# Third attention of a small transformer: queries and keys projected already transposed, rotary halves swapped by ScalarE's copies, scores placed between the output products

## The chip, the cores and the metric

The kernel runs on one core of a Trainium2 chip. A core has five engines that work side by side and meet through semaphores: TensorE (PE, matrix products, from SBUF into the eight PSUM banks; PEld is its weight loads), VectorE (DVE), ScalarE (ACT), GpSimd (POOL, which reaches SBUF alone) and SyncE (SP, which issues the transfers here). The metric is the device time of one execution in microseconds, the median of several.

## The reference, cut to what matters

Four blocks follow one another on x of [4, 256, 256]: a quantised cross attention, a mixture of experts, a latent cross attention, and a block of grouped attention with experts. The change lies in the grouped attention, the third attention of the kernel:

```python
h = _rmsnorm(hidden_states, ln1_w)
q = (h @ Wq).reshape(B, S, NH, HD)        # NH = 32 heads of HD = 128
k = (h @ Wk).reshape(B, S, KVH, HD)       # KVH = 4
v = (h @ Wv).reshape(B, S, KVH, HD)
q = _rope(q, pos)                         # [x1*cos - x2*sin, x1*sin + x2*cos]
k = _rope(k, pos)                         # x1, x2: lower and upper half of a head
scores = einsum(q, k) / sqrt(HD)          # each key head serves 8 query heads
attn = softmax(causal(scores))
x = resid + einsum(attn, v) @ Wo
```

## The kernel before, in words

B = 4 batches of S = 256 tokens, 4 key heads: the stage runs through 16 groups n, one batch and one key head with its 8 query heads each; batches are the inner loop, so every fourth group takes new weights (`renew`, `edge`). The order on every engine is written out by hand; there is no scheduler. `pipelined` calls `begin`, then `step(cur, nxt)` fifteen times, then `finish`: while group `cur` is turned, attended and multiplied with the output weights, group `nxt` is projected and scored.

Every product is made in three matmuls of rounded fp32 (`split3`, lines 84 to 86: high by high, high by low, low by high), so each operand exists as a `_hi` (ACT copies and rounds it) and a `_lo` (DVE subtracts the rounded one from the exact one).

One group before:
- PE, `project` (line 1763): six pieces, two token tiles by `CHUNKS` of 256 (key and value), 512 and 512 columns (four heads each). Tokens come out on the partitions. Between them `turn_probs` (line 1783) transposes the probabilities of `cur`.
- ACT, `copied` (line 1576), brings each piece from its bank to `qkv` in SBUF. DVE, `roped_tile` (line 1652), multiplies a whole tile of nine heads (1152 columns) by the cosines into `roped` (1657), half of it by the sines into `rot` (1659) and adds (1662); POOL, `rotate` (1551), makes the other half of `rot`.
- PE, `attend` (1794), four pairs of heads, then `output` (1823), four times 12 matmuls into bank 7 (`Y`).
- PE, `turn_key` and `turn_heads` (1810, 1819), 2 + 16 transposes of roped tiles into banks 0 and 1, each batch of which ACT (1601, 1605) rounds to `T_hi` and DVE (1679, 1684) takes to `T_lo`; `scores` (1834) for two heads at a time follow.
- DVE, `maxima` (masked maxima, line 91), `inverse` (1691); ACT, `exps` (1612); POOL, `normalise` (1547). `residual` (1726) adds `Y` to x and frees bank 7; `keep_values` (1716) splits the values.
- POOL also makes the low parts of new weights, `gpsimd_weights` (1406) and `wo_low` (1541), every fourth group.

The last group of the second attention already projects group 0 (`grouped.project`, `grouped.copied`, `grouped.roped`).

## Time and profile before

| | |
|---|---|
| median of 3 runs | 1324.17 us (1323.37 to 1324.56) |
| profiled execution, its own time | 1326.67 us |
| its span, first to last instruction | 1324.9 us |
| PE busy | 1198.4 us (90%) |
| DVE busy | 915.2 us (69%) |
| ACT busy | 734.6 us (55%) |
| POOL busy | 483.5 us (36%) |
| granted PE clock, mean | 0.960 |

The table gives sums over all stages. A busy PE isn't PE at its peak, since matmuls overlap: the distance between two starts says what one costs. Rows further down are in order of time: the start, the duration (of all instructions merged in the row, "x4"), the engine, the line of the kernel, the operation, what is written and read, the shape, and in brackets how long the engine sat idle before it and what ended that.

### The profile page before, as it was taken

How to read it: one execution, taken by the hardware profiler on the slowest of the kernel's cores; microseconds unless marked ns; L12 is line 12 of the kernel's file. 1: busy time of each engine (PE TensorE's matmuls, PEld its weight loads, DVE VectorE, ACT ScalarE, POOL GpSimd, SP SyncE). 2: the span in 40 equal slices, each digit the busy share in tenths (PEclk: the TensorE clock that was granted, in tenths of full speed). 3: DMA queues.
4: the chain of work that ended last, by engine and by line, in shares of the span. 5: the costliest groups of instructions: out<-in, count | busy, mean ns of one | idle time of the engine just before them, and what ended most of it. 6: DMA issues, size and time to landing. Idle time of an engine off the chain costs nothing. (4 is left out here: it accounts for less than half of the span.)

```text
span 1324.9 us, 22217 instructions
## 1 busy us (share of the span) xinstructions
PE 1198.4 (90%) x7996; PEld 1037.7 (78%) x7998; DVE 915.2 (69%) x2502; ACT 734.6 (55%) x1825; POOL 483.5 (36%) x674
## 2 busy tenths in 40 slices
PE   4788479999699999799989998998996899999998
PEld 3666358888578887699889898988995788888887
DVE  7799755745567787788888887787885544454444
ACT  2588343333398888576655666766556333333332
POOL 0655231221175444444543535455332122222221
PEclk9899679999699999899999999999999899999999
DMA  7000011220200000000100010000001333323231
GB/s 292 1 1 2 29 57 52 80 80 28 82 16 27 1 1 1 32 1 1 41 33 1 1 41 33 1 1 0 1 1 33 104 111 112 106 103 105 107 110 60
DMA packets 19004, 62.76 MB, mean 47 GB/s; under 512 B 2888, under 2 KB 4552, under 8 KB 17360
## 3 DMA queue, kind: packets, MB, share of 16 engines
q1 hardware_dynamic: 18896, 61.36, 13.3%
q8 instruction: 64, 1.05, 0.3%
q14 instruction: 44, 0.36, 0.1%
HBM read 60.13 MB, written 1.21 MB: 46 GB/s over the span
## 5 line engine op out<-in xcount | busy, mean ns | idle before, releaser
L1052 POOL TENSOR_TENSOR f_w_lo<-f_stage,f_w_hi 128x768 fp32r<-128x768 f32 x49 | 90.9, 1856 | 328.2 <-ACT f_w_hi L1078 328.2
L1547 POOL TENSOR_TENSOR ga_prob<-ga_prob,ga_rinv 128x128 f32<-128x128 f32 (+1 forms) x256 | 120.5, 508 | 179.6 <-DVE ga_rinv L1691 179.6
L84 PE MATMUL bank<-f_h_hi,f_w_hi 128*128 128x512 f32 x392 | 156.2, 398 | 0.0
L86 PE MATMUL bank<-f_h_hi,f_w_lo 128*128 128x512 f32 x392 | 155.8, 398 | 0.0
L1116 ACT ACTIVATE f_act_hi<-bank 128x512 fp32r<-128x512 f32 x98 | 58.6, 598 | 174.5 <-DVE bank L1216 174.5
L85 PE MATMUL bank<-f_h_lo,f_w_hi 128*128 128x512 f32 x392 | 155.3, 396 | 0.0
L1212 DVE TENSOR_TENSOR f_silu_weighted<-bank,f_wb 128x512 f32<-128x512 f32 x96 | 66.3, 691 | 118.8 <-ACT bank L1108 118.7
L84 PE MATMUL bank<-f_w_hi,f_act_hi 128*128 128x256 f32 x392 | 111.1, 283 | 4.8 <-DVE f_act_lo L1218 4.8
L1612 ACT ACTIVATE ga_prob<-ga_prob,ga_nmax 128x128 f32<-128x128 f32 (+1 forms) x256 | 112.6, 448 | 1.5 <-DVE ga_nmax L91 1.5
L1218 DVE TENSOR_TENSOR f_act_lo<-bank,f_act_hi 128x512 fp32r<-128x512 f32 x98 | 67.8, 692 | 65.2 <-ACT f_act_hi L1116 65.2
L86 PE MATMUL bank<-f_w_hi,f_act_lo 128*128 128x256 f32 x392 | 111.4, 284 | 0.0
L85 PE MATMUL bank<-f_w_lo,f_act_hi 128*128 128x256 f32 x392 | 111.2, 284 | 0.0
L1108 ACT ACTIVATE bank<-bank 128x512 f32<-128x512 f32 x96 | 55.9, 583 | 85.5 <-PE bank L86 85.4
L2019 POOL TENSOR_TENSOR la_prob<-la_prob,la_rinv 128x512 f32<-128x512 f32 x64 | 66.1, 1043 | 62.6 <-DVE la_rinv L2129 62.6
L86 PEld LDWEIGHTS bank<-f_h_hi,f_w_lo 128*128 128x128 f32 x392 | 74.2, 189 | 17.3
L85 PEld LDWEIGHTS bank<-f_h_lo,f_w_hi 128*128 128x128 f32 x392 | 75.0, 191 | 13.6
L84 PEld LDWEIGHTS bank<-f_h_hi,f_w_hi 128*128 128x128 f32 x392 | 75.0, 191 | 13.1
L84 PE MATMUL bank<-ga_T_hi 128*128 128x256 f32 x256 | 76.6, 299 | 8.8 <-DVE ga_T_lo L1684 8.8
L84 PEld LDWEIGHTS bank<-f_w_hi,f_act_hi 128*128 128x128 f32 x392 | 75.0, 191 | 10.7 <-DVE f_act_lo L1218 6.7
L1668 DVE TENSOR_TENSOR ga_pT_lo<-bank,ga_pT_hi 128x384 fp32r<-128x384 f32 x128 | 63.7, 551 | 23.2 <-ACT ga_pT_hi L1591 23.2
L91 DVE CUSTOM_DVE_ANT_0 ga_prob<-bank,ga_causal 128x128 f32<-128x128 f32 (+1 forms) x256 | 78.4, 349 | 0.0
L85 PEld LDWEIGHTS bank<-f_w_lo,f_act_hi 128*128 128x128 f32 x392 | 74.8, 191 | 3.9
(338 smaller groups left out, 3782.4 us busy)
## 6 DMA issues: line engine op xcount, KB each, us to landing
f_wb<-f_w_rows SPq DMA_DIRECT2D x40, 512.0 KB, 4.2
f_stage<-in_f_weights SPq DMA_DIRECT2D x49, 384.0 KB, 3.1
ga_stage_w<-in_ga_w SPq DMA_DIRECT2D x4, 1280.0 KB, 5.6
ga_stage_wo<-in_ga_wo SPq DMA_DIRECT2D x4, 1024.0 KB, 4.8
la_wo<-in_la_wo SPq DMA_DIRECT2D x1, 2048.0 KB, 14.9
x<-in_x SPq DMA_DIRECT2D x1, 1024.0 KB, 4.9
la_ctxT<-in_ctxT SPq DMA_DIRECT2D x1, 1024.0 KB, 7.3
qa_mask<-in_mask SPq DMA_DIRECT2D x1, 1024.0 KB, 11.0
```

What stands on the lines that cost most here:

```text
L84: pe.matmul(out, ah, bh, start=start, stop=False, skip_group_check=True)
L85: pe.matmul(out, ah, bl, start=False, stop=False, skip_group_check=True)
L86: return pe.matmul(out, al, bh, start=False, stop=stop, skip_group_check=True)
L91: return dve.tensor_tensor_reduce(out, scores, mask, -1.0, LARGE, ALU.add, ALU.min, nmax)
L1052: pool.tensor_tensor(w_lo[j][:], stage[j][:], w_hi[j][:].bitcast(F32), ALU.subtract).then_inc(s_lo, 1)
L1116: act.activation(act_hi[c][:], UP[c][:], ACT.Copy).then_inc(s_ahi, 1)
L1212: dve.tensor_tensor(sgw[:], GATE[c][:], wb[r % NWB][:, c * CH:(c + 1) * CH], ALU.mult).then_inc(s_sgw, 1)
L1218: dve.tensor_tensor(act_lo[c][:], UP[c][:], act_hi[c][:].bitcast(F32), ALU.subtract).then_inc(s_alo, 1)
L1547: pool.tensor_tensor(prob[:, h, cols], prob[:, h, cols], rinv[:, h, t:t + 1].broadcast_to([P, cols.stop - cols.start]), ALU.mult).then_inc ...
L1612: act.activation(prob[:, h, cols], prob[:, h, cols], ACT.Exp, scale=-1.0, bias=nmax[:, h, t:t + 1], accum_out=rsum[:, h, t:t + 1]).then_in ...
L1668: dve.tensor_tensor(pT_lo[:, h, :], TURNED[h][:, 0:S + P], pT_hi[:, h, :].bitcast(F32), ALU.subtract).then_inc(s_pTl, 1)
L2019: pool.tensor_tensor(prob[:, u], prob[:, u], rinv[:, u, :].unsqueeze(2).broadcast_to([P, 2, S]), ALU.mult).then_inc(s_prob, 1)
```

## The change

Queries and keys are projected with the weights as the stationary operand, so that heads come out with their 128 dimensions on the partitions and the 256 tokens along the columns: what the scores need, without transposes. The rotation then needs the two halves of a head swapped across partitions 0 to 63 and 64 to 127. ACT does this while it copies out of the bank (two copies of 64 partitions for each piece); POOL multiplies the swapped heads by the sines in place, DVE multiplies the bank by the cosines and later adds. There are five pieces instead of six: the key with the values, then four pairs of heads. The values still come with tokens on the partitions, 128 columns to a matmul, straight from the bank into `val_hi` (ACT) and `val_lo` (DVE), which are now kept for two groups. `T_hi` and `T_lo` are made from `roped` in SBUF. The first three heads' scores stand between the four output products, the scores' banks are 4, 5, 6, 4, 5, 7, 6, 7 instead of 4 to 7 twice, and the attend's are 1, 2, 3, 0.

```diff
-TURNS = [(), (0, 1), (2, 3), (4, 5), (6,), (7,)]
+TURNS = [(), (0, 1), (2, 3), (4, 5), (6, 7)]
+PIECES = 5
+CHUNK_OF = (0, 1, 1, 2, 2)
...
-    qkv = put("qkv", [P, 2, QKV])
-    val_hi, val_lo = put("val_hi", [P, 2, HD], F32R), put("val_lo", [P, 2, HD], F32R)
+    swap = put("swap", [P, NR, S])
+    val_hi, val_lo = put("val_hi", [P, 2, 2, HD], F32R), put("val_lo", [P, 2, 2, HD], F32R)
...
+    SCORE = [bank[i] for i in (4, 5, 6, 4, 5, 7, 6, 7)]
+    OUT = [bank[i] for i in (1, 2, 3, 0)]
+    def piece(tile, m):
+        return tile[:, REP:, :] if m == 0 else tile[:, 2 * m - 2:2 * m, :]
...
+        def sines(n):
+            for m in range(PIECES):
+                pool.wait_ge(s_sw, 2 * (PIECES * n + m + 1))
+                pool.tensor_tensor(piece(swap, m), piece(swap, m), table(sin, m), ALU.mult).then_inc(s_sin, 1)
...
+    def swapped(act, m, n=0):
+        act.wait_ge(s_q, PIECES * n + m + 1)
+        src, dst = piece_view(n, m), piece(swap, m)
+        for to, frm in ((slice(0, HD // 2), slice(HD // 2, HD)), (slice(HD // 2, HD), slice(0, HD // 2))):
+            act.activation(dst[to], src[frm], ACT.Copy).then_inc(s_sw, 1)
         if m == 0:
-            wait_from_one(act, s_val, 2 * n)
-        act.activation(qkv[:, t, lo:lo + w], piece_bank(n, m)[:, 0:w], ACT.Copy).then_inc(s_qc, 1)
+            act.activation(val_hi[:, n % 2], piece_bank(n, 0)[:, S:].rearrange("p (t d) -> p t d", t=2),
+                           ACT.Copy).then_inc(s_vh, 1)
...
+    def cosine(dve, m, n=0):
         dve.wait_ge(s_const, 64)
+        dve.wait_ge(s_sw, 2 * (PIECES * n + m + 1))
+        if m == 0:
+            dve.wait_ge(s_vh, n + 1)
+        dve.tensor_tensor(piece(roped, m), piece_view(n, m), table(cos, m), ALU.mult).then_inc(s_cos, 1)
...
+        def roped_sum(n, m):
+            dve.wait_ge(s_sin, PIECES * n + m + 1)
+            dve.wait_ge(s_cos, PIECES * n + m + 1)
+            dve.tensor_tensor(piece(roped, m), piece(roped, m), piece(swap, m), ALU.add).then_inc(s_rope, 1)
+
+        def low(n, m):
+            dve.wait_ge(s_Th, PIECES * n + m + 1)
+            dve.scalar_tensor_tensor(piece(T_lo, m), piece(roped, m), SCALE if m else 1.0, piece(T_hi, m).bitcast(F32),
                                      ALU.mult, ALU.subtract).then_inc(s_Tl, 1)
...
+            maxima(nxt.n, (2, 3))
+            residual(cur.n, cur.inner)
+            maxima(nxt.n, range(4, REP))
...
+        rows = slice(nxt.inner * S, (nxt.inner + 1) * S)
+        heads = (REP,) if m == 0 else (2 * m - 2, 2 * m - 1)
+        for j, h in enumerate(heads):
+            for k in range(KD):
+                cols = slice(h * HD, (h + 1) * HD)
+                last = split3(pe, piece_bank(n, m)[:, j * S:(j + 1) * S], (w_hi[:, k, cols], w_lo[:, k, cols]),
+                              (h_hi[:, k, rows], h_lo[:, k, rows]), k == 0, k == KD - 1)
+        if m == 0:
+            for t in range(2):
+                rows = tokens(2 * nxt.inner + t)
+                cols = slice(NR * HD, (NR + 1) * HD)
+                for k in range(KD):
+                    last = split3(pe, piece_bank(n, m)[:, S + t * HD:S + (t + 1) * HD],
+                                  (h_hi[:, k, rows], h_lo[:, k, rows]),
+                                  (w_hi[:, k, cols], w_lo[:, k, cols]), k == 0, k == KD - 1)
...
-        def turn_key(n):
-            for t in range(2):
-                pe.wait_ge(s_rope, 2 * n + t + 1)
-                last = pe.transpose(bank[0][:, t * P:(t + 1) * P], roped[:, t, REP, :], env.ident[:])
...
-                if h == 3:
+                if h == 5:
                     wait_from_one(pe, s_add, n)
-                if h >= 4:
-                    pe.wait_ge(s_max, 2 * (REP * n + h - 4) + 2)
-                pe.wait_ge(s_Tl, 5 * n + 2 + h // 2)
+                if h in (3, 4, 6, 7):
+                    pe.wait_ge(s_max, 2 * (REP * n + {3: 0, 4: 1, 6: 2, 7: 5}[h]) + 2)
+                pe.wait_ge(s_Tl, PIECES * n + 2 + h // 2)
...
-            attend(cur.n, lambda p: p < 2 and pe.wait_ge(s_qc, 2 * NCH * nxt.n + 2 * NCH - 1 + p))
+            attend(cur.n, lambda p: pe.wait_ge(s_cos, PIECES * nxt.n + p + 2))
             pe.wait_ge(s_wolo, cur.outer + 1)
-            output(cur.n, 0)
-            output(cur.n, 1)
-            scored(nxt.n, lambda i: output(cur.n, i))
+            for i in range(4):
+                output(cur.n, i)
+                if i < 3:
+                    scores(nxt.n, (i,))
+            scores(nxt.n, range(3, REP))
```

DVE, a step of the third attention from the first pT_lo on, before (`ga_` marks the stage's tiles, `ga_oT_lo` the low part of the attend's result, `x<-bank,x` the residual):

```order
L1668 TENSOR_TENSOR ga_pT_lo<-bank,ga_pT_hi 128x384 x4
L1657 TENSOR_TENSOR ga_roped<-ga_qkv,ga_cos 128x1152
L1659 TENSOR_TENSOR ga_rot<-ga_qkv,ga_sin 128x9x64
L1662 TENSOR_TENSOR ga_roped<-ga_roped,ga_rot 128x1152
L1668 TENSOR_TENSOR ga_pT_lo<-bank,ga_pT_hi 128x384 x4
L1674 TENSOR_TENSOR ga_oT_lo<-bank,ga_oT_hi 128x512 x2
L1657 TENSOR_TENSOR ga_roped<-ga_qkv,ga_cos 128x1152
L1659 TENSOR_TENSOR ga_rot<-ga_qkv,ga_sin 128x9x64
L1662 TENSOR_TENSOR ga_roped<-ga_roped,ga_rot 128x1152
L1674 TENSOR_TENSOR ga_oT_lo<-bank,ga_oT_hi 128x512 x2
```

DVE, the same step in the changed kernel, from the last pieces' cosines on:

```order
L1675 TENSOR_TENSOR ga_pT_lo<-bank,ga_pT_hi 128x384 x2
L1687 TENSOR_TENSOR ga_roped<-ga_roped,ga_swap 128x256
L1666 TENSOR_TENSOR ga_roped<-bank,ga_cos 128x512
L1675 TENSOR_TENSOR ga_pT_lo<-bank,ga_pT_hi 128x384 x2
L1687 TENSOR_TENSOR ga_roped<-ga_roped,ga_swap 128x512
L1681 TENSOR_TENSOR ga_oT_lo<-bank,ga_oT_hi 128x512
L1687 TENSOR_TENSOR ga_roped<-ga_roped,ga_swap 128x512
L1691 SCALAR_TENSOR_TENSOR ga_T_lo<-ga_roped,ga_T_hi 128x256
L1691 SCALAR_TENSOR_TENSOR ga_T_lo<-ga_roped,ga_T_hi 128x512
L1681 TENSOR_TENSOR ga_oT_lo<-bank,ga_oT_hi 128x512
```

The whole tiles' sums that stood ahead of the later pT_lo are gone; in front of the last two pT_lo stands the key's sum alone, and the pairs' sums alternate with oT_lo and T_lo behind them.

PE, a batch of transposes between two heads' scores, before (`ga_roped` against the identity is a transpose, `ga_T` the scores):

```order
L86 MATMUL bank<-ga_T_hi,ga_T_lo 128x256
L1819 MATMUL bank<-ident,ga_roped 128x128 x4
L84 MATMUL bank<-ga_T_hi 128x256
L85 MATMUL bank<-ga_T_lo,ga_T_hi 128x256
L86 MATMUL bank<-ga_T_hi,ga_T_lo 128x256
```

PE, the end of an output product, one head's scores and the start of the next output product in the changed kernel:

```order
L86 MATMUL bank<-ga_wo_hi,ga_oT_lo 128x256
L84 MATMUL bank<-ga_T_hi 128x256
L85 MATMUL bank<-ga_T_lo,ga_T_hi 128x256
L86 MATMUL bank<-ga_T_hi,ga_T_lo 128x256
L84 MATMUL bank<-ga_T_hi 128x256
L85 MATMUL bank<-ga_T_lo,ga_T_hi 128x256
L86 MATMUL bank<-ga_T_hi,ga_T_lo 128x256
L84 MATMUL bank<-ga_wo_hi,ga_oT_hi 128x256
```

The transposes between the scores are gone, and six matmuls of one head stand where the next output product followed before.

## Rows read from the trace of the kernel before

**Rows 1.** Stretches: from:to and length, busy time (x instructions), granted clock, DMA.
```profile
586.00:1017.00 431.00, 409.51 (x2923) 377.59 (x2922) 344.16 (x982) 278.50 (x828) 191.34 (x280) 0.99 0.04 12
```

**Rows 2.** Order of time, DVE: the residual adds of some groups.
```profile
613.76 0.69 DVE L1726 TENSOR_TENSOR x<-bank,x 128x512 f32<-128x512 f32 x1
...
642.78 0.69 DVE L1726 TENSOR_TENSOR x<-bank,x 128x512 f32<-128x512 f32 x1
...
670.65 0.69 DVE L1726 TENSOR_TENSOR x<-bank,x 128x512 f32<-128x512 f32 x1
...
703.75 0.69 DVE L1726 TENSOR_TENSOR x<-bank,x 128x512 f32<-128x512 f32 x1
...
788.50 0.69 DVE L1726 TENSOR_TENSOR x<-bank,x 128x512 f32<-128x512 f32 x1
...
820.06 0.69 DVE L1726 TENSOR_TENSOR x<-bank,x 128x512 f32<-128x512 f32 x1
```

**Rows 3.** Order of time, PE, the ordinary group between 699 and 728.
```profile
704.98 0.60 PE L1819 MATMUL bank<-ident,ga_roped 128*128 128x128 f32 x4
705.34 0.36 PE L84 MATMUL bank<-ga_T_hi 128*128 128x256 f32 x1
...
709.32 0.36 PE L84 MATMUL bank<-ga_T_hi 128*128 128x256 f32 x1 [0.45 <-DVE ga_T_lo L1684]
...
710.83 0.28 PE L84 MATMUL bank<-ga_w_hi,ga_h_hi 128*128 128x256 f32 x1
...
711.53 0.39 PE L84 MATMUL bank<-ga_w_hi,ga_h_hi 128*128 128x512 f32 x1
...
720.35 0.48 PE L84 MATMUL bank<-ga_pT_hi,ga_val_hi 128*128 128x512 f32 x1
```

**Rows 4.** Waits from 614 to 958: waiter, awaited, us in total, times, longest.
```profile
PE bank L84 <- DVE ga_pT_lo L1668: 6.7, 3, 2.3
...
PE bank L1810 <- DVE ga_roped L1662: 2.7, 3, 0.9
```

**Rows 5.** Order of time, POOL and DVE, around the output weights and in a quiet group.
```profile
682.50 4.59 POOL L1541 TENSOR_TENSOR ga_wo_lo<-ga_stage_wo,ga_wo_hi 128x2048 fp32r<-128x2048 f32 x1
...
685.74 2.56 DVE L1657 TENSOR_TENSOR ga_roped<-ga_qkv,ga_cos 128x1152 f32<-128x1152 f32 x1
...
709.88 5.63 POOL L1547 TENSOR_TENSOR ga_prob<-ga_prob,ga_rinv 128x128 f32<-128x128 f32 x12 [0.33 <-DVE ga_rinv L1691]
715.84 1.42 POOL L1557 TENSOR_TENSOR ga_rot<-ga_qkv,ga_sin 128x576 f32<-128x576 f32 x1 [0.33 <-ACT ga_qkv L1581]
...
717.12 1.36 DVE L1657 TENSOR_TENSOR ga_roped<-ga_qkv,ga_cos 128x1152 f32<-128x1152 f32 x1
```

**Rows 6.** Order of time, PE: products of 128 columns in earlier stages.
```profile
64.39 0.34 PE L598 MATMUL bank<-qa_ident_r,qa_qd 128*128 128x128 f32 x2
64.56 0.33 PE L598 MATMUL bank<-qa_ident_r,qa_kd 128*128 128x128 f32 x2
...
167.20 2.08 PE L804 MATMUL bank<-la_key_w,la_kvcT 64*128 64x128 f32 x16
```

**Rows 7.** Order of time, DVE: instructions back to back.
```profile
720.46 1.94 DVE L1668 TENSOR_TENSOR ga_pT_lo<-bank,ga_pT_hi 128x384 fp32r<-128x384 f32 x4
...
727.31 1.28 DVE L1674 TENSOR_TENSOR ga_oT_lo<-bank,ga_oT_hi 128x512 fp32r<-128x512 f32 x2
```

**Rows 8.** Order of time, ACT: two heads' exponentials; a copy and two pT copies.
```profile
711.86 0.40 ACT L1612 ACTIVATE ga_prob<-ga_prob,ga_nmax 128x128 f32<-128x128 f32 x1
...
712.74 0.40 ACT L1612 ACTIVATE ga_prob<-ga_prob,ga_nmax 128x128 f32<-128x128 f32 x1
...
715.17 0.60 ACT L1581 ACTIVATE ga_qkv<-bank 128x512 f32<-128x512 f32 x1
715.66 0.87 ACT L1591 ACTIVATE ga_pT_hi<-bank 128x384 fp32r<-128x384 f32 x2
```

**Rows 9.** Order of time, PE: the first transposes of the stage.
```profile
550.57 0.66 PE L1810 MATMUL bank<-ident,ga_roped 128*128 128x128 f32 x2 [4.69 <-issue]
```

More of the change, by code:

```diff
@@ L1527, in grouped_attention, with piece_bank, piece_view, table @@
     TURNED = [bank[4 + h % 4] for h in range(REP)]
+    SCORE = [bank[i] for i in (4, 5, 6, 4, 5, 7, 6, 7)]
+    OUT = [bank[i] for i in (1, 2, 3, 0)]
+    def piece(tile, m):
+        return tile[:, REP:, :] if m == 0 else tile[:, 2 * m - 2:2 * m, :]
+    def piece_bank(n, m):
+        return bank[m % 4] if n else bank[m % 2]
+    def piece_view(n, m):
+        v = piece_bank(n, m)[:].rearrange("p (h n) -> p h n", h=2)
+        return v[:, 0:1, :] if m == 0 else v
+    def table(v, m, rows=slice(0, P)):
+        return v[rows].unsqueeze(1).broadcast_to([rows.stop - rows.start, 1 if m == 0 else 2, S])
     def sync(sp):
@@ L1569, in gpsimd @@
         pool.wait_ge(s_const, 64)
-        rotate(0)
+        sines(0)
         ahead.gpsimd_rstd(pool, B - 1)
@@ L1591, in pT_copy, with outputs, high @@
             act.activation(pT_hi[:, h, :], TURNED[h][:, 0:S + P], ACT.Copy).then_inc(s_pTh, 1)
[L1593 to L1594 removed]
+        def outputs(n, pairs):
+            for p in pairs:
                 act.wait_ge(s_o, 4 * n + p + 1)
[L1596 removed]
+                act.activation(oT_hi[:, 2 * p:2 * p + 2, :], OUT[p][:].rearrange("p (h n) -> p h n", h=2),
                                ACT.Copy).then_inc(s_oh, 1)
[L1599 to L1606 removed]
+        def high(n, m):
+            act.wait_ge(s_rope, PIECES * n + m + 1)
+            act.activation(piece(T_hi, m), piece(roped, m), ACT.Copy, scale=SCALE if m else 1.0).then_inc(s_Th, 1)
         def exps(n, heads):
@@ L1728, in begin @@
         def begin(first):
-            def between():
-                keep_values(0)
-                ahead.vector_normalise(dve, B - 1)
+            for m in range(3):
+                roped_sum(0, m)
+            for m in range(3):
+                low(0, m)
             ahead.vector_stats(dve, B - 1)
-            scored(0, between)
+            maxima(0, (0,))
+            for m in (3, 4):
+                roped_sum(0, m)
+            for m in (3, 4):
+                low(0, m)
+            maxima(0, (1, 2))
+            ahead.vector_normalise(dve, B - 1)
+            maxima(0, range(3, REP))
+            inverse(0, REP - 2)
+            inverse(0, REP - 1)
         def step(cur, nxt, edge, renew):
@@ L1738, in step @@
                 ahead.vector_lo(dve, B - 1, bank[3])
-            pT_low(cur.n, range(0, 4))
-            roped_tile(dve, 0, nxt.n)
-            pT_low(cur.n, range(4, REP))
-            outputs_low(cur.n, (0, 1))
-            roped_tile(dve, 1, nxt.n)
-            outputs_low(cur.n, (2, 3))
-            def between():
-                residual(cur.n, cur.inner)
-                keep_values(nxt.n)
-            scored(nxt.n, between)
+            for m in range(PIECES):
+                cosine(dve, m, nxt.n)
+                pT_low(cur.n, TURNS[m])
+                if m == 3:
+                    roped_sum(nxt.n, 0)
+            roped_sum(nxt.n, 1)
+            outputs_low(cur.n, (0,))
+            roped_sum(nxt.n, 2)
+            low(nxt.n, 0)
+            low(nxt.n, 1)
+            outputs_low(cur.n, (1,))
+            roped_sum(nxt.n, 3)
+            low(nxt.n, 2)
+            outputs_low(cur.n, (2,))
+            roped_sum(nxt.n, 4)
+            outputs_low(cur.n, (3,))
+            maxima(nxt.n, (0,))
+            low(nxt.n, 3)
+            maxima(nxt.n, (1,))
+            low(nxt.n, 4)
+            maxima(nxt.n, (2, 3))
+            residual(cur.n, cur.inner)
+            maxima(nxt.n, range(4, REP))
+            inverse(nxt.n, REP - 2)
+            inverse(nxt.n, REP - 1)
         def finish(last):
@@ L1868, in step @@
                 ahead.tensor_turn(pe, B - 1, bank[3])
-            for m in range(2 * NCH):
+            for m in range(PIECES):
                 project(pe, nxt, m)
@@ L2110, in rotate @@
             def rotate(n, tiles=(0, 1)):
-                for t in tiles if n < B * NG else ():
+                for t in tiles:
+                    if n == B * NG:
+                        grouped.cosine(dve, t)
+                        continue
                     dve.wait_ge(s_qc, 2 * n + t + 1)
```

184 lines of the change are left out of this document (52 added, 132 removed).

## The prediction

> **What bounds the kernel now.** I read the busy time by stretch first, then TensorE's (PE's) order of time inside one group, then the waits. The changed stage is the third attention, 16 groups from the transpose of 550.57 [rows 9] to about 1017. From 586 to 1017 PE is busy 409.5 of 431 us at a granted clock of 0.99, the full one of its two levels (2.4 GHz) [rows 1]; VectorE (DVE), ScalarE (ACT) and GpSimd (POOL) all have room there. So what counts is PE's work, and PE's waits.
>
> The residual adds mark the groups: 613.76, 642.78, 670.65, 703.75 [rows 2], distances of 29.02, 27.87 and 33.10 us. The pattern has a period of four: 29.02 for the group in which POOL splits the next weights, 27.87 for the next, 33.10 for the one after POOL has split the next output weights, 27.87 for the ordinary one. Such a cycle costs 117.9 us and comes three times; in the second its long distance is 820.06 - 788.50 = 31.56 [rows 2]. In an ordinary group PE waits once, 0.45 us [rows 3], so it holds 27.3 us of PE work. The longer groups are waits of PE for DVE [rows 4]: 6.7 us in three of them for an attend whose pT_lo was late, 2.7 in three for the key's transpose. DVE was late because its roped sum stood in line ahead of those pT_lo and waited for POOL, which was busy 4.59 us with the output weights [rows 5].
>
> **The change, PE's work per ordinary group.** Taken out: 18 transposes of roped heads. Four take 705.34 - 704.98 = 0.36 us [rows 3], 0.09 each, so 18 x 0.09 = 1.6 us, and the matmul behind each batch starts slowly (about 0.1 twice): 1.8 in all. Projections before, with the 24 turns of probabilities between them: 720.35 - 710.83 = 9.52 [rows 3]; less 24 x 0.09 that is 7.3 us. A matmul of 256 columns takes (711.53 - 710.83)/6 = 0.117 there [rows 3]. After: the nine heads are 54 matmuls of 256 columns, 54 x 0.12 = 6.5, and the values 12 matmuls of only 128 columns. No row has a rounded-fp32 product that narrow. The nearest is a rounded-fp32 transpose of 128 columns, two in 64.56 - 64.39 = 0.17, 0.085 each; far on the other side is a plain fp32 product of 128 columns, 16 in pairs in 2.08 us, 0.26 a pair [rows 6]. Half of a 256-column step would be 0.06. I take 0.085, because type and width agree: 1.0 us, with bounds 0.7 and 3.1. Projections come to 7.5, and PE's work to 27.3 - 1.8 + 0.2 = 25.7 us.
>
> **New waits of PE, by laying the new order out.** Time 0 is the first projection of a group. Prices are distances between starts: DVE 0.60 for 512 columns and 0.47 for 384 [rows 7], about 0.34 for 256; ACT 0.49 for 512 and 0.38 for 384 [rows 8], 0.27 for 256, 0.88 for a head's exponentials [rows 8]; POOL 0.93 a head [rows 5] and, scaled from 576 columns in 1.42 [rows 5], 1.27 for 512.
> - ACT now makes two half copies for each one: 4 x 2 x 0.49 + 3 x 0.27 = 4.7 us instead of 4 x 0.49 + 2 x 0.27 = 2.5. A piece costs ACT 0.98 + 0.75 = 1.73 with its two pT copies, PE 12 x 0.12 + 6 x 0.09 = 2.0, so ACT keeps up: last swap at 10.6, last pT_hi at 11.4. The copies land beside PE's projections and cost nothing there; that cover is gone if a half copy took over 0.65.
> - POOL: normalise ends about 3.8 after time 0 (the last exponentials end at 1.9, then 0.93 a head), the five sines run behind the swaps and end at 11.9. The sums need them at 10.1 and from 12.2 on: hidden.
> - DVE: last pT_lo 12.2; sum 1 12.8; oT_lo 0 13.4; sum 2 14.0; key and first heads' T_lo 15.0; oT_lo 1 15.6; sum 3, T_lo 2, oT_lo 2 17.4; sum 4, oT_lo 3 18.7. The key's sum is made earlier, between pT_lo 5 and the last cosine.
> - PE: projections and turns end at 9.9 (7.5 + 24 x 0.09, rounded up for the slow first matmul behind turns), attends 14.2 (the columns of 36 matmuls of 256), output 0 15.65 (12 matmuls), scores 0 16.4 (6), output 1 17.8, scores 1 18.5, output 2 20.0, scores 2 20.7, output 3 22.15, scores 3 22.9, scores 4 23.6. Each needed part is ready 0.6 us or more ahead. So the scores really fill the old gap at the T_lo wait [rows 3].
> - Then a wait that is new: scores 5 go into bank 7, where the output product stands until the residual has read it. On DVE the residual stands behind maxima 3, and these wait for scores 3, which drain by 23.05: 23.05 + 0.05 + 0.63 (two maxima and an inverse, by columns) + 0.69 (the residual's own duration [rows 2]) = 24.4, so PE stands 0.9. Scores 7 wait for maxima 5: 0.15. Queued behind the residual on DVE are the maxima of heads 4 to 7, and behind those ACT's last exponentials, which end just as the next swap could start.
>
> The group becomes 25.7 + 1.05 + 0.15 for handovers = 26.9 us, 1.0 less than 27.87.
>
> **The long groups.** attend and pT_lo no longer stand behind a sum that needs POOL; only the key's sum still does. In the group with the weights, POOL's 7 us stand ahead of normalise; the turns get each head about a microsecond ahead of need: 27.0. In the next two groups the sines start at 8.3 to 8.5 (behind late normalise, then behind the 4.59 of the output weights), and end at 14 to 15. There sums 1 and 2 meet running sines. What that costs the trace shows: a DVE product of two SBUF operands began at 685.74 while POOL was in its 4.59 us from 682.50, and took 2.56 us where it else takes 1.36 [rows 5]; it ran only when POOL was through. So I let each of the two sums wait for the end of the sine in progress: the chain to scores 0 is 1.7 late, less 0.6 of slack, 1.1 us, so 28.0 each. The Trainium skill, page "SBUF — State Buffer", section "Who interferes with whom", says that a DVE instruction with two SBUF inputs and a GpSimd one that reads SBUF exclude one another for the whole instruction; the rows agree with it; since T_lo and the sums all have two SBUF operands here, while T_lo read a bank before, it speaks against this change. Without it the two groups would be 26.9 and the sum 6.6 us better.
>
> Four groups: 26.9 + 27.0 + 28.0 + 28.0 = 109.9 instead of 117.9, 8.0 less; with the cycle that had 31.56, 6.4. Three cycles: 22.4. Two ordinary groups more: 2.0. The first group: PE sat 4.69 us for the roped tile there [rows 9]; sums in pieces and a residual that stands ahead of them start the scores some 4 to 5 us sooner, but the split of the output weights then falls on the layer norm on DVE, and ACT enters the next projections late. Bounds 0 and 4, I take 2. The end: 0.4. **Sum: 22.4 + 2.0 + 2 + 0.4 = 26.8 us.**
>
> The profiled execution took 1326.67 us (span 1324.9); less 26.8 that is 1299.9. It lies 2.5 above the median of 1324.17, so the median becomes 1297.4, and I say 1297.
>
> **Rivals.**
> - *The narrow value products are dear (slower).* If the 12 products of 128 columns cost as plain fp32, 0.26 [rows 6], a group gains 12 x 0.175 = 2.1 us, in PE's own work and at its first piece, from which ACT and DVE are timed. 16 groups: 33.6 - 26.8 = 6.8 us slower, 1331. It decides from 0.085 + 26.8/(16 x 12) = 0.225 each. For it: every product of this type in the trace has 256 columns or more. Against: the transposes of 128 columns at 0.085. Chance 0.10.
> - *DVE's chain has no slack.* The sums and T_lo wait for POOL in ordinary groups too, since sine 4 ends only 0.3 us ahead of sum 1. A sine is 1.27, less the slack 0.6, and some of it recurs at the next sum: about 1.0 a group, 16 us: 1313. Chance 0.16.
> - *The new waits don't appear.* Then a group is PE's 25.7, four of them with nothing lost at the weights 103; 14.9 x 3 - 1.6 + 2 x 2.2 + 4 = 51: 1273. Against it stands bank 7, which the order itself forces. With half of it, 1283. Chance 0.10.
> - *My forecast*, 1288 to 1307: 0.62. A remainder of 0.02 is split.
>
> **How the numbers follow.** The range reaches from half the third rival to beyond the second, whose end is one more half microsecond a group (16 x 0.4 = 6): 1280 to 1319. It leaves out the slow values and the full third rival, under 2 in 10. About 0.2% (2.6 us) is what a measurement here can tell from no change. Faster: the forecast, the second and third rival, less a small part of the second: 0.85. Slower: the first rival, 0.10. The same: 0.05, between.
>
> **What would show it.** Right: residual adds 26.9 apart in ordinary groups, one PE wait of about 0.9 for the residual ahead of scores 5; the groups behind the weight splits at 28; value products 0.085 apart; ACT's half copies 0.49 apart; a sum on DVE lengthened only where a sine runs. Wrong: products of 128 columns over 0.2 apart; PE waiting at output 0 or scores 0 in every group; PE waiting for turns because normalise is late; a clock below 0.95 in the stage.

## The result, and the profile after

The changed kernel takes 1313.89 us (median of 4 runs, 1313.43 to 1315.07) against 1324.37 for the kernel before beside it: a ratio of 0.9923, with a 95% interval of 0.9906 to 0.9940. That is 10.5 us less. 1297 was forecast, 27 us less. The profiled execution has a span of 1312.1 us (1324.9 before) and a mean granted clock of 0.957 (0.960 before). Two executions of experiments further down, one of e3's five (4615.79 us) and one of e9's six (2293.36 us), took far longer than the others of the same kernel and stand in none of the ratios.

The stage is measured from PE's first projection of group 0 to the last residual add. In what follows `pT_lo` is the low part of the turned probabilities, `oT_lo` (the output remainder) that of the attend's result, `T_lo` that of the roped heads; a sine is one of POOL's five products with the sines, and a sum is DVE's addition of such a product to the one with the cosines. First PE's order of time in the changed kernel: five first projections of a group, and the last add on DVE.

```profile
527.20 0.28 PE L84 MATMUL bank<-ga_h_hi,ga_w_hi 128*128 128x256 f32 x1
...
594.82 0.28 PE L84 MATMUL bank<-ga_h_hi,ga_w_hi 128*128 128x256 f32 x1
...
676.84 0.28 PE L84 MATMUL bank<-ga_h_hi,ga_w_hi 128*128 128x256 f32 x1
...
708.41 0.28 PE L84 MATMUL bank<-ga_h_hi,ga_w_hi 128*128 128x256 f32 x1
...
962.10 0.28 PE L84 MATMUL bank<-ga_h_hi,ga_w_hi 128*128 128x256 f32 x1
```

```profile
1003.87 0.69 DVE L1710 TENSOR_TENSOR x<-bank,x 128x512 f32<-128x512 f32 x1 [4.38 <-PE bank L86]
```

The whole is 1003.87 - 527.20 = 476.7 us. Before, the same marks stand at 529.58 and 1016.57, 487.0 us. So the stage gave 10.3 us, as much as the medians did; the two profiles also differ by 2.4 us ahead of the stage, where the work is the same. Split by such marks (a group lasts from its first projection to the next group's; a cycle is the pattern of four of [rows 2]):

| stretch | before | after | gain | forecast |
|---|---|---|---|---|
| start: groups 0 and 1 projected | 63.39 | 67.62 | -4.2 | 2 |
| one group between | 27.87 | 27.43 | 0.4 | 1.0 |
| three cycles, 12 groups | 352.02 | 339.86 | 12.2 | 22.4 |
| last group, to the last add | 43.71 | 41.77 | 1.9 | 1.4 |
| sum | 486.99 | 476.67 | 10.3 | 26.8 |

A cycle, 117.9 us before, is now 27.25 (the weights are split), 27.35, 31.57 (after the output weights) and 27.23: 113.4 in place of the 109.9 forecast. So three of the four kinds of group came out near the forecast, one didn't, and the start lost time. The waits of PE in the stage after the change (waiter, awaited, us in total, times, longest), to be held against [rows 4]:

```profile
PE bank L84 <- DVE x L1710: 10.3, 15, 0.7
PE bank L84 <- DVE ga_pT_lo L1675: 7.3, 3, 2.5
PE bank L84 <- DVE ga_nmax L91: 6.0, 2, 5.8
PE bank L84 <- DVE ga_T_lo L1691: 3.8, 1, 3.8
PE bank L1805 <- DVE ga_pT_lo L1675: 1.2, 1, 1.2
```

The first is the new wait for the residual, in each of 15 steps. The second is the old one of [rows 4], three times, undiminished (6.7 before): a roped sum still stands in its way. The third and fourth belong to the start.

**An ordinary group**, on PE, to be held against [rows 3]: the wait ahead of the scores of head 5, the key, the values, the first pair, its turns, the second pair, the first attend.

```profile
705.88 0.38 PE L84 MATMUL bank<-ga_T_hi 128*128 128x256 f32 x1 [0.69 <-DVE x L1710]
...
708.41 0.28 PE L84 MATMUL bank<-ga_h_hi,ga_w_hi 128*128 128x256 f32 x1
...
709.12 0.22 PE L84 MATMUL bank<-ga_w_hi,ga_h_hi 128*128 128x128 f32 x1
709.18 0.27 PE L85 MATMUL bank<-ga_w_lo,ga_h_hi 128*128 128x128 f32 x1
709.29 0.28 PE L86 MATMUL bank<-ga_w_hi,ga_h_lo 128*128 128x128 f32 x1
709.40 0.28 PE L84 MATMUL bank<-ga_w_hi,ga_h_hi 128*128 128x128 f32 x1
...
710.41 0.33 PE L84 MATMUL bank<-ga_h_hi,ga_w_hi 128*128 128x256 f32 x1
711.88 0.82 PE L1805 MATMUL bank<-ident,ga_prob 128*128 128x128 f32 x6
712.46 0.36 PE L84 MATMUL bank<-ga_h_hi,ga_w_hi 128*128 128x256 f32 x1
...
718.74 0.48 PE L84 MATMUL bank<-ga_pT_hi,ga_val_hi 128*128 128x512 f32 x1
```

The twelve value products take 710.41 - 709.12 = 1.29 us, 0.11 each from start to start. Projections with turns end 718.74 - 708.41 = 10.33 after the group's start (9.9 was laid out).

**The group after the output weights**: POOL, DVE and PE, each in order of time.

```profile
680.79 4.60 POOL L1559 TENSOR_TENSOR ga_wo_lo<-ga_stage_wo,ga_wo_hi 128x2048 fp32r<-128x2048 f32 x1
685.34 5.73 POOL L1572 TENSOR_TENSOR ga_swap<-ga_swap,ga_sin 128x256 f32<-128x256 f32 x5
```

```profile
688.58 2.77 DVE L1687 TENSOR_TENSOR ga_roped<-ga_roped,ga_swap 128x256 f32<-128x256 f32 x1
691.27 0.68 DVE L1666 TENSOR_TENSOR ga_roped<-bank,ga_cos 128x512 f32<-128x512 f32 x1
691.88 1.01 DVE L1675 TENSOR_TENSOR ga_pT_lo<-bank,ga_pT_hi 128x384 fp32r<-128x384 f32 x2
```

```profile
693.03 0.47 PE L84 MATMUL bank<-ga_pT_hi,ga_val_hi 128*128 128x512 f32 x1 [2.44 <-DVE ga_pT_lo L1675]
...
694.23 0.55 PE L84 MATMUL bank<-ga_wo_hi,ga_oT_hi 128*128 128x256 f32 x1
694.58 0.42 PE L85 MATMUL bank<-ga_wo_lo,ga_oT_hi 128*128 128x256 f32 x1
```

The output weights make POOL late, so its five sine products run without a pause from 685.34 to 691.07. DVE's sum of the key, for which the first of these is enough, was issued at 688.58, as the fourth sine had just begun, and ended at 691.35, just behind the fifth and last. Behind it in DVE's queue stand the last cosine and the last two pT_lo, and for these PE waits 2.44 us; from 694.23 on its matmuls of 256 columns start 0.21 us apart in place of 0.12, the lower of the two clocks (1.2 GHz; granted 0.50 from 694.2 to 697.5). Together that is nearly all of the 4.2 us by which this group exceeds its neighbours.

**The start**: POOL, DVE and PE.

```profile
554.36 4.55 POOL L1559 TENSOR_TENSOR ga_wo_lo<-ga_stage_wo,ga_wo_hi 128x2048 fp32r<-128x2048 f32 x1 [3.21 <-ACT ga_wo_hi L1603]
```

```profile
555.28 4.20 DVE L1448 TENSOR_SCALAR x<-x,ga_moments,ga_rstd 128x256 f32<-128x256 f32 x2
```

```profile
562.20 0.58 PE L84 MATMUL bank<-ga_T_hi 128*128 128x256 f32 x1 [5.82 <-DVE ga_nmax L91]
```

The two normalising instructions of DVE took 0.73 us before the change and 4.20 now, since they meet POOL's low part of the output weights. Before, POOL was through at 557.70 and they came behind it:

```profile
553.14 4.56 POOL L1541 TENSOR_TENSOR ga_wo_lo<-ga_stage_wo,ga_wo_hi 128x2048 fp32r<-128x2048 f32 x1
```

```profile
558.23 0.73 DVE L1446 TENSOR_SCALAR x<-x,ga_moments,ga_rstd 128x256 f32<-128x256 f32 x2
```

Now the maxima behind them are late, and PE stands 5.82 us. The granted clock of the stretches 527 to 565, 565 to 595 and 595 to 986 is 0.86, 0.90 and 0.99 (before: 0.91, 1.00 and 0.99).

### The profile page after: what moved, and what is told of

Its sections match the earlier page's. It is cut to its first block and busy times, and to the rows that moved or that the text cites. A ratio compares the mean times of both kernels' runs of the same rounds, so it can differ in the third digit from the quotient of the medians.

```text
span 1312.1 us, 22872 instructions
## 1 busy us (share of the span) xinstructions
PE 1185.8 (90%) x8188; PEld 1046.0 (80%) x8190; DVE 890.7 (68%) x2550; ACT 793.6 (60%) x1905; POOL 524.8 (40%) x722
## 5 line engine op out<-in xcount | busy, mean ns | idle before, releaser
L1572 POOL TENSOR_TENSOR ga_swap<-ga_swap,ga_sin 128x512 f32<-128x512 f32 (+1 forms) x80 | 93.9, 1188 | 32.1 <-ACT ga_swap L1594 32.1
L1594 ACT ACTIVATE ga_swap<-bank 64x512 f32<-64x512 f32 (+1 forms) x160 | 88.0, 550 | 21.0 <-PE bank L86 17.7
L91 DVE CUSTOM_DVE_ANT_0 ga_prob<-bank,ga_causal 128x128 f32<-128x128 f32 (+1 forms) x256 | 80.5, 351 | 28.6 <-PE bank L86 28.6
L1666 DVE TENSOR_TENSOR ga_roped<-bank,ga_cos 128x512 f32<-128x512 f32 (+1 forms) x80 | 51.0, 637 | 68.3 <-ACT ga_swap L1594 35.0
L84 PE MATMUL bank<-ga_T_hi 128*128 128x256 f32 x256 | 77.5, 303 | 20.4 <-DVE x L1710 10.3
L84 PE MATMUL bank<-ga_h_hi,ga_w_hi 128*128 128x256 f32 x288 | 87.1, 302 | 0.0
```

Of the source, the lines that this page charges most:

```text
L84: pe.matmul(out, ah, bh, start=start, stop=False, skip_group_check=True)
L91: return dve.tensor_tensor_reduce(out, scores, mask, -1.0, LARGE, ALU.add, ALU.min, nmax)
L1572: pool.tensor_tensor(piece(swap, m), piece(swap, m), table(sin, m), ALU.mult).then_inc(s_sin, 1)
L1594: act.activation(dst[to], src[frm], ACT.Copy).then_inc(s_sw, 1)
```

## The experiments

Each changes one thing in the changed kernel, unless it says otherwise. "Three groups" are those after new output weights.

**e1: the key's sum behind the last pT_lo.**

```diff
                 pT_low(cur.n, TURNS[m])
-                if m == 3:
-                    roped_sum(nxt.n, 0)
+            roped_sum(nxt.n, 0)
             roped_sum(nxt.n, 1)
```

> The changed kernel with one edit: VectorE's sum of the roped key stands behind the last remainder of the turned probabilities, no longer between the sixth and the fourth cosine product. Theory: in the three groups that follow a new output weight this sum is what holds the last two remainders back (2.77 us where 0.42 is its usual time, and TensorE waits 2.44 us for them, then runs some 3 us at the lower clock). With the sum out of the way the wait goes: the three groups fall from 31.3 to 31.6 us to 27.4 to 28.5, in all 9 to 12.5 us, so 1301 to 1305 us. Rival: the sines are late anyway, so whatever VectorE does next waits as long (the first output product for its remainder, the first scores for the key): the groups keep 30.5 us or more, at most 3 us in all, 1311 to 1314 us. Ordinary groups: 27.2 by both; slower there, if the key's later sum is late for the first scores.

Measured: 1307.95 us, ratio 0.9872 (0.9856 to 0.9887), above the 1301 to 1305 expected. The three groups fell to 28.6 us each, the others rose by 0.2 to 27.4. DVE and PE in such a group:

```profile
691.52 1.01 DVE L1675 TENSOR_TENSOR ga_pT_lo<-bank,ga_pT_hi 128x384 fp32r<-128x384 f32 x2
692.45 1.25 DVE L1687 TENSOR_TENSOR ga_roped<-ga_roped,ga_swap 128x256 f32<-128x256 f32 x2
```

```profile
692.68 0.47 PE L84 MATMUL bank<-ga_pT_hi,ga_val_hi 128*128 128x512 f32 x1 [0.38 <-DVE ga_pT_lo L1675]
...
694.44 0.36 PE L84 MATMUL bank<-ga_wo_hi,ga_oT_hi 128*128 128x256 f32 x1 [0.47 <-DVE ga_oT_lo L1681]
```

pT_lo now runs while POOL is in its sines, at its usual 0.5 us each: it reads a bank and one SBUF operand. The sums come when the sines end anyway. The 2.44 us are gone but for 0.38; 0.47 came back at the output remainder, and the clock didn't fall. So the place of that one sum was worth 3 us in each of three groups. It isn't free: 0.2 us in every other group, which is why the whole gained 6 us and not 9.

**e2: seven eighths of the output weights' low part left out, from the second key head on.**

```diff
-            pool.tensor_tensor(wo_lo[:], stage_wo[:], wo_hi[:].bitcast(F32), ALU.subtract).then_inc(s_wolo, 1)
+            part = slice(0, REP) if g == 0 else slice(0, 1)
+            pool.tensor_tensor(wo_lo[:, part, :], stage_wo[:, part, :], wo_hi[:, part, :].bitcast(F32),
+                               ALU.subtract).then_inc(s_wolo, 1)
```

> The changed kernel, but GpSimd makes the remainder of the output weight in full only for the first key head; for the other three it makes one eighth of it (256 of 2048 columns), so that seven eighths of that product are left out and the output weight's remainder is stale. Theory: the 4.6 us of this one instruction on GpSimd's queue are why the five sine products after it end at +14 us of the group, and why the key's sum stands still: without them the three groups take 27.3 to 28 us instead of 31.3 to 31.6, in all 10 to 12.5 us, 1301 to 1304 us; the first group stays at 30.46. Rival: ScalarE's copy of the output weight (1.90 us ahead of the swaps) makes the swaps late, and the sines with them: then the three groups keep 30 us or more, 1309 to 1314 us.

Measured: 1304.36 us, ratio 0.9845 (0.9829 to 0.9860), 0.4 us above the span expected. The three groups take 28.05 us; the start keeps its length (67.8). The row is now 0.74 us long, the sines wait for their swaps, and the key's sum takes 0.41 us in its old place:

```profile
681.26 0.74 POOL L1560 TENSOR_TENSOR ga_wo_lo<-ga_stage_wo,ga_wo_hi 128x256 fp32r<-128x256 f32 x1
...
689.06 0.41 DVE L1689 TENSOR_TENSOR ga_roped<-ga_roped,ga_swap 128x256 f32<-128x256 f32 x1
```

So 3.4 of the 4.2 us come from POOL's 4.6. What is left, 0.7, goes with a wait of 0.37 for pT_lo, while ACT enters these groups 1.90 us late behind its copy of the output weights: a small share for the rival.

**e7: a pause on POOL ahead of the fourth sine.**

```diff
                 pool.wait_ge(s_sw, 2 * (PIECES * n + m + 1))
+                if n and m == 3:
+                    pool.wait_ge(s_rope, PIECES * n + 1)
```

> The changed kernel with one wait more: from the second group on, GpSimd's fourth sine product waits for VectorE's sum of the roped key; no data asks for it. Theory: the key's sum, which reads and writes SBUF alone, doesn't wait for data (its sine is done by then) but for a pause on GpSimd, and GpSimd leaves none between sine products that stand ready. With the pause the sum takes 0.4 us behind the sine that is running, in place of 2.77 us, the last remainders come some 2 us earlier and the 2.44 us wait falls to under 0.8 us: the three groups after a new output weight take 27.8 to 29 us in place of 31.3 to 31.6, in all 7 to 11 us, 1303 to 1307 us. Rival: the sum is slow because of its data or the running sine alone, or the sines that end later hold the sums behind it: the three groups keep 31 us and more, 1313 to 1318 us.

Measured: 1314.03 us, ratio 0.9926 (0.9913 to 0.9938), no gain, and the rival's time. The mechanism showed all the same: POOL and DVE in one of the three groups.

```profile
687.66 3.25 POOL L1574 TENSOR_TENSOR ga_swap<-ga_swap,ga_sin 128x256 f32<-128x256 f32 x3
691.43 2.54 POOL L1574 TENSOR_TENSOR ga_swap<-ga_swap,ga_sin 128x512 f32<-128x512 f32 x2 [0.52 <-ACT ga_swap L1596]
```

```profile
690.88 0.41 DVE L1689 TENSOR_TENSOR ga_roped<-ga_roped,ga_swap 128x256 f32<-128x256 f32 x1
...
693.01 1.51 DVE L1689 TENSOR_TENSOR ga_roped<-ga_roped,ga_swap 128x512 f32<-128x512 f32 x1
```

The sum of the key takes 0.41 us, right behind the third sine (690.91) and in the pause. (The row names a swap as what ended the pause; the added wait for the sum was the last one.) The next sum, issued at 693.01, again ended only behind the last sine, 691.43 + 2.54. The three groups fell to 28.8. But the wait stands in every group, holds the last two sines back there, and with them the sums: ordinary groups rose from 27.23 to 27.9 with a PE wait of 0.42 at the output remainder. My expectation had the three groups right and left out the other twelve.

**e3: the normalising ahead of the maxima of heads 1 and 2, at the start.**

```diff
-            maxima(0, (1, 2))
             ahead.vector_normalise(dve, B - 1)
-            maxima(0, range(3, REP))
+            maxima(0, range(1, REP))
```

> The changed kernel with one edit at the start of the stage: VectorE normalises the last batch element ahead of the maxima of heads 1 and 2, not behind them. Theory: where it stands these two instructions fall into GpSimd's remainder of the output weight (554.36 for 4.55 us) and take 4.20 us instead of 0.73, and TensorE waits 5.82 us for the maxima behind them, then runs the first 7 us of the next group at the lower clock. Ahead of it they are through when that starts: the wait falls to under 1.5 us and the next group from 30.5 to about 27.5 us, in all 4 to 7 us, 1307 to 1310 us. Rival: VectorE's chain sets the start's end all the same, and the time only moves to the maxima: under 1.5 us, 1312.5 to 1314.5 us.

Measured: 1304.69 us, ratio 0.9847 (0.9831 to 0.9863), a larger gain than expected. The start fell from 67.6 to 61.2 us, 2.2 less than before the change. DVE, POOL, PE:

```profile
552.06 0.73 DVE L1448 TENSOR_SCALAR x<-x,ga_moments,ga_rstd 128x256 f32<-128x256 f32 x2
```

```profile
553.29 4.58 POOL L1559 TENSOR_TENSOR ga_wo_lo<-ga_stage_wo,ga_wo_hi 128x2048 fp32r<-128x2048 f32 x1 [3.21 <-ACT ga_wo_hi L1603]
```

```profile
553.92 0.58 PE L84 MATMUL bank<-ga_T_hi 128*128 128x256 f32 x1 [2.49 <-DVE ga_nmax L91]
```

The same two instructions take 0.73 us when they are through before POOL begins. PE's waits for maxima fall from 6.0 to 2.5 us, and the next group runs at the full clock (granted 1.00 from 560 to 587.3): 27.43 in place of 30.46 us. In the profiles 6.4 us of the stage answer to this; the medians, from other runs, say 9 to 10, with about 3 us of uncertainty between two such ratios.

**e4: the residual ahead of the maxima of head 3.**

```diff
-            maxima(nxt.n, (2, 3))
+            maxima(nxt.n, (2,))
             residual(cur.n, cur.inner)
-            maxima(nxt.n, range(4, REP))
+            maxima(nxt.n, range(3, REP))
```

> The changed kernel with one edit: VectorE adds the residual ahead of the maxima of head 3, not behind them. Theory: the scores of head 5 wait for this addition (0.69 us of idle in every group), while VectorE has stood idle for 1.1 to 1.4 us just ahead of the maxima of head 3, with the last output product already done; so the addition costs nothing there: 0.6 to 1.0 us a group in 15 groups, 9 to 14 us, 1300 to 1305 us. Rival: the wait passes on to the maxima of heads 3 to 5, on which the last scores wait: under 0.25 us a group, 1310 to 1314 us.

Measured: 1312.03 us, ratio 0.9902 (0.9887 to 0.9918): only 2 us, the rival's time, but not by the rival's road. Ordinary groups did fall by 0.94 to 26.3 us, in which PE waits for nothing; DVE's idle time took the residual in. But the group before the three, in which POOL comes late out of the split of the weights, rose from 27.35 to between 28.7 and 30.1. POOL, then DVE, then PE:

```profile
640.69 6.84 POOL L1412 TENSOR_TENSOR ga_w_lo<-ga_stage_w,ga_w_hi 128x512 fp32r<-128x512 f32 x3 [7.35 <-ACT ga_w_hi L1406]
647.47 7.50 POOL L1565 TENSOR_TENSOR ga_prob<-ga_prob,ga_rinv 128x128 f32<-128x128 f32 x16
654.91 5.75 POOL L1572 TENSOR_TENSOR ga_swap<-ga_swap,ga_sin 128x256 f32<-128x256 f32 x5
```

```profile
657.89 3.05 DVE L1687 TENSOR_TENSOR ga_roped<-ga_roped,ga_swap 128x256 f32<-128x256 f32 x1
```

```profile
662.62 0.47 PE L84 MATMUL bank<-ga_pT_hi,ga_val_hi 128*128 128x512 f32 x1 [1.94 <-DVE ga_pT_lo L1675]
```

It is the same picture as after the output weights: five sines without a pause, the key's sum of 3.05 us, PE's wait for pT_lo (1.94). That wait is 1.90 to 1.94 us in each of the three groups of this kind; behind it the two groups of 30 us also ran some 3 us at the lower clock (granted 0.68 from 662.6 to 668.0), the one of 28.7 didn't (1.00 from 889.7 to 896.0). In the changed kernel the wait for the residual had given POOL the time; there the same sum takes 0.95 us:

```profile
656.46 5.93 POOL L1572 TENSOR_TENSOR ga_swap<-ga_swap,ga_sin 128x256 f32<-128x256 f32 x5
```

```profile
660.27 0.95 DVE L1687 TENSOR_TENSOR ga_roped<-ga_roped,ga_swap 128x256 f32<-128x256 f32 x1
```

It got in between the fourth sine, which ended at 660.94, and the fifth, whose swaps ACT had ended at 660.77, 0.17 us before. In e4 these swaps ended 1.0 us before the fourth sine did, and in the group after the output weights 0.8 us before, and there the sum had to wait for the fifth too. So "ready" means ready some time ahead; how long isn't shown. Thus the wait that I had called new covered another, and taking it away alone uncovers it.

**e6: the scores behind all output products again** (one part of the change undone).

```diff
                 output(cur.n, i)
-                if i < 3:
-                    scores(nxt.n, (i,))
-            scores(nxt.n, range(3, REP))
+            scores(nxt.n, range(REP))
...
-            maxima(nxt.n, (0,))
             low(nxt.n, 3)
-            maxima(nxt.n, (1,))
             low(nxt.n, 4)
-            maxima(nxt.n, (2, 3))
             residual(cur.n, cur.inner)
-            maxima(nxt.n, range(4, REP))
+            maxima(nxt.n, range(REP))
```

> One part of the change undone: the scores of heads 0 to 2 stand behind all four output products again, not between them; VectorE's order follows (residual behind the output remainders and the key's scaled remainders, then all maxima). Theory: between output products the scores gave VectorE and ScalarE the time for the next output remainder and the next maxima; without them each output product waits some 0.5 us for its remainder and the last scores for maxima, against 0.7 us that the earlier residual gives back: 1 to 1.5 us more a group, 1326 to 1338 us. Rival: the place of the scores is worth nothing, and the gain of the change is that of the roped heads alone: 1310 to 1318 us.

Measured: 1313.60 us, ratio 0.9923 (0.9910 to 0.9936), the same as the changed kernel. Ordinary groups are 27.15 us. Two output products stand for their remainder, not three times 0.5 us: they start 0.49 and 0.39 us behind the matmul before, in place of 0.12. In all the output products take 6.51 us from start to start against 5.67 in e4, and that is the whole difference between e6's ordinary group and e4's. So as the change places the residual, the scores between the output products bring nothing: what they fill, the residual's wait takes away. With the residual early (e4) the same order gives 0.9 us a group.

**e10: the values as one product in place of three** (8 of 12 products of 128 columns left out).

```diff
-                    last = split3(pe, piece_bank(n, m)[:, S + t * HD:S + (t + 1) * HD],
-                                  (h_hi[:, k, rows], h_lo[:, k, rows]),
-                                  (w_hi[:, k, cols], w_lo[:, k, cols]), k == 0, k == KD - 1)
+                    last = pe.matmul(piece_bank(n, m)[:, S + t * HD:S + (t + 1) * HD], h_hi[:, k, rows],
+                                     w_hi[:, k, cols], start=k == 0, stop=k == KD - 1)
```

> The changed kernel with the value projection as one rounded product in place of three: 8 of 12 products of 128 columns a group are left out, so the values lose their low parts. It prices these products and tells whether TensorE sets the ordinary group. Theory: TensorE does, and one costs 0.110 us (start to start in the changed kernel's trace): the ordinary group falls by 0.88 to 26.35 us, those after a new output weight by less, in all 10 to 13 us, 1301 to 1304 us. Rival: the price of the prediction, 0.085 us: ordinary group 26.55 us, 1304 to 1306 us. Rival: ScalarE's 2.13 us for each pair of heads (two half copies of 0.61 us and two of 0.45 us) against TensorE's 2.09 sets the pace, and less work on TensorE gives only a wait: ordinary group 27.0 us and more, 1310 to 1314 us.

Measured: 1305.54 us, ratio 0.9867 (0.9851 to 0.9884). Ordinary groups took 26.34, 0.89 us less: 0.111 for each of the eight products, and PE sets the ordinary group, not ACT. (The time alone would also fit the rival of 0.085, but its group was to be 26.55.) The whole gained less than the 10 us expected, for the reason that e4 met: the group ahead of the three rose to 28.6 with 1.9 us of wait for pT_lo.

**e5, e8, e9: the placements together.** e5 is e1, e3 and e4 in one. e8 moves the key's sum only in the two groups of four in which POOL is late. e9 also makes the first output remainder ahead of the sums there:

```diff
                 pT_low(cur.n, TURNS[m])
-                if m == 3:
+                if m == 3 and cur.inner in (1, 2):
                     roped_sum(nxt.n, 0)
+            late = cur.inner in (0, 3)
+            if late:
+                outputs_low(cur.n, (0,))
+                roped_sum(nxt.n, 0)
             roped_sum(nxt.n, 1)
-            outputs_low(cur.n, (0,))
+            if not late:
+                outputs_low(cur.n, (0,))
```

> The three placements of e1, e3 and e4 together in the changed kernel. With the residual alone (e4) the ordinary group fell to 26.3 us, but the group in which GpSimd splits the next weights ahead of its row scaling rose to 30 us, since the key's sum stood still there too (3.05 us). Theory: with the key's sum behind the remainders this wait is gone as well, so the gains add up: ordinary groups 26.4 to 26.6 us, the weights' groups under 27.3, those after a new output weight 27.6 to 28.2, the start as in e3: 1281 to 1288 us. Rival: with the residual's slack used up VectorE is late everywhere behind its sums, and the waits come back ahead of the output products: ordinary groups 27 us and more, 1292 to 1300 us.

> As e5, but the key's sum stands late only in the two groups of four in which GpSimd comes late to its sines (behind the next weights and behind the output weight); in the other two it keeps its place ahead of the fourth cosine product. Theory: late everywhere it costs the other groups about 0.18 us each (27.41 against 27.23 us in e1: the first output product and the first scores start slowly), so 1 to 2 us less than e5: 1280 to 1286 us. Rival: no difference from e5 beyond 0.5 us.

> As e8, and in the two late groups of four VectorE makes the first output product's remainder ahead of the sums of the key and of the first pair of heads, not between them. Theory: in e8 TensorE waits 0.55 to 0.6 us for that remainder in these groups, since the sums ahead of it stand still until GpSimd's last sine is done, while the remainder itself reads a PSUM bank and could go; with it first the wait goes, and the scores behind the first output product wait in its place for no more than half of that: 0.3 to 0.5 us in each of seven groups, 2 to 3.5 us less than e8's 1287.4: 1284 to 1285.5 us. Rival: the first scores wait for the sums as long as the product waited: no difference, 1286.5 to 1288.5 us.

| | us | ratio (95%) | ordinary group | group ahead of the three | three groups | start |
|---|---|---|---|---|---|---|
| changed kernel | 1313.89 | 0.9923 (0.9906 to 0.9940) | 27.23 | 27.35 | 31.5 | 67.6 |
| e5 | 1288.85 | 0.9733 (0.9720 to 0.9747) | 26.5 | 27.25 | 28.1 | 58.9 |
| e8 | 1287.42 | 0.9724 (0.9711 to 0.9737) | 26.3 | 27.15 | 28.1 | 59.2 |
| e9 | 1285.79 | 0.9705 (0.9693 to 0.9718) | 26.3 | 26.6 | 27.7 | 58.9 |

Together the three give more than they add up to one by one: from the first projection to the start of the last group the profiles fell by 7.1 (e1), 6.6 (e3) and 2.3 us (e4), 15.9 in all, and by 24.7 in e5; by the medians it is 17.0 and 25.0. The wait that e4 uncovers is the one that e1 takes away. e5 missed its span by a microsecond; PE waits 0.26 to 0.68 us for the first output remainder in seven groups. e8 is 1.4 us under e5, as forecast for the difference, though above the 1280 to 1286 expected; the intervals of the ratios overlap, while each of its executions is under each of e5's. In e9, 0.3 us above its span, the wait for the first output remainder is gone; of PE's waits for DVE in the steps these are left (waiter, awaited, us in total, times, longest):

```profile
PE bank L84 <- DVE ga_pT_lo L1675: 1.8, 3, 0.6
...
PE bank L84 <- DVE ga_T_lo L1691: 1.1, 4, 0.3
```

e9 is the best version, 39 us under the kernel before and 28 under the changed one, with the same work on each engine: only the order of a few DVE instructions differs.

## Why the prediction was right and wrong, point by point

Faster was right, and 1313.9 lies in the range of 1280 to 1319, though outside the 1288 to 1307 that had a chance of 0.62. The size was wrong: 10.3 us of the stage in place of 26.8. The table above says where 16.5 us are missing: 10.2 in the cycles, 6.2 at the start, 0.6 in the group between; the end gave 0.5 more.

- *PE's work, 25.7 us.* e4's ordinary group, in which PE waits for nothing, is 26.3; with the 0.15 for handovers 25.85 was forecast. The term that was too small is the narrow product: 0.11 us each and not 0.085, 1.29 us in place of 1.0 (e10: 0.111). The nearest row was the wrong one by 30%; the rival that they cost 0.26 fell. Most of the rest is the first matmul behind each pair's turns, 0.20 us to the next start: the 54 products of 256 columns took 6.74 us and not 6.5.
- *The new wait for the residual, 0.9, and 0.15 for the last scores.* The first is right: e4 takes it away, and 0.94 us go. The second doesn't show: PE waits for maxima at the start alone. With 0.4 too little for the work and 0.1 too much for the waits, the ordinary group is 27.23, and not 26.9: 0.64 gained, not 1.0.
- *The long groups.* Here a step failed: "attend and pT_lo no longer stand behind a sum that needs POOL; only the key's sum still does", and then I priced sums 1 and 2 and gave the key's sum no price. It stands ahead of the last two pT_lo, and I let each sum wait for the sine in progress alone. It waited past the sine in progress and the whole next one as well, since that stood ready (in e4 past two more). That is 31.5 in place of 28.0, three times: 10.4 us, the whole miss of the cycles. With that one sum moved (e1) a cycle has 110.9 us, near the 109.9 forecast. The group ahead of these, forecast at 28.0 too, came to 27.35; the lateness forecast for it appears only once the group is shorter (e4, e10).
- *The weights' own group, 27.0*: 27.25, right.
- *The first group, 2 us gained, with bounds of 0 and 4.* It lost 4.2. The scores did start 4.0 us sooner, 20.9 us behind the first projection of group 0 in place of 24.9; the loss came behind them. I had written that "the split of the output weights then falls on the layer norm on DVE", and gave it no number, though [rows 5] had a DVE instruction held to the end of exactly that POOL instruction. It costs 3.5 us on DVE, and the lower clock around PE's wait costs again. With the normalising out of its way (e3) the start is 2.2 us under the one before, which is the 2 that was forecast for it; as that was taken from between two bounds and not worked out, the agreement is luck.
- *ACT's half copies, 0.49 each.* They take 0.61: from the first of two to what follows them 682.69 - 681.46 = 1.23, in place of 0.98. With the two pT copies, 0.90 and not 0.75, a piece costs ACT 2.13, and PE 2.09. It stayed hidden, as e10 shows, but with none of the cover that I had put at 0.27 us: that was gone at 0.61, below the 0.65 that I had named.

```profile
681.46 1.21 ACT L1594 ACTIVATE ga_swap<-bank 64x512 f32<-64x512 f32 x2
682.69 0.88 ACT L1607 ACTIVATE ga_pT_hi<-bank 128x384 fp32r<-128x384 f32 x2
683.60 1.21 ACT L1594 ACTIVATE ga_swap<-bank 64x512 f32<-64x512 f32 x2
```

- *The rivals.* "DVE's chain has no slack" gave 1313, the measured time, by another road: it wanted a wait for sums in every ordinary group, and there the profile shows none. "The new waits don't appear" is what e4 makes by hand; its 1273 left out that the waits were covering POOL. (Half the way to it is 1285, not 1283.)
- The Trainium skill, page "SBUF — State Buffer", section "Who interferes with whom", was weighed in the prediction with one sine as the price. Its rule, that the two engines block one another for the whole of an instruction, agrees with 0.41 against 2.77 us (e7 against the change), and so does its sentence that a DVE instruction with at most one SBUF input doesn't contend, with pT_lo under running sines in e1. The same section says that `tensor_scalar` can enter the modes that contend; the start's 4.20 against 0.73 agrees with that, though the runs show the hold and not the mode. I had read past it. In the runs the block lasted over the next POOL instructions too, where they stood ready.

## What to carry to other kernels

When one engine's instruction can be held off by another engine's, price it by the end of the other's whole ready queue, not of the instruction in progress, and look at what stands behind it in its own queue: here one sum of 0.4 us ahead of two remainders cost 3 us a time, and moving it cost 0.2 us in each of the other groups (which e8 leaves as they were). A wait that a change adds can cover another that is not yet seen. So remove such waits together, and don't judge one by what it gives alone: e4 gave 2 us, and with e1 and e3 the three gave 8 us more than one by one. Name a collision in a prediction only with a number for it.
